# Pair 49's product taken twice in an adaptive-layer and FFN kernel: for its maximum on four 64x64 parts, and again behind the last pair

## The chip, the core and the metric

The kernel runs on one core of a Trainium2 chip. The core has a matrix engine (TensorE, PE in the profile), a vector engine (VectorE, DVE), a scalar engine (ScalarE, ACT), GpSimd (POOL) and SyncE (SP), which here only issues transfers. The engines run their own instruction streams and wait for each other by semaphores. Data lies in SBUF (128 partitions), in PSUM, where TensorE writes, and in the device's memory, reached by DMA. The metric is the device's time for one execution in microseconds (us). Before the change three timed runs gave 354.33, 354.45 and 355.01 us, median 354.45 us.

## What is computed

For each of 128 sequences, x is 64 x 1024 and a 64 x 64 matrix is picked from 16 by an index. y = matrix^T x. Then y is quantized with one scale taken from the maximum of |y| over *all* sequences, multiplied with a quantized 1024 x 1024 weight, scaled back, and bias and x are added.

```python
def cond(x, weights, condition):
    W = weights[condition]
    return jnp.einsum('bct,bcd->bdt', x, W)

def ffn(x, weight, bias):
    input_scale = jnp.maximum(jnp.max(jnp.abs(x)) / FP8_MAX, EPS)
    x_q = jnp.round(jnp.clip(x / input_scale, -FP8_MAX, FP8_MAX))
    weight_scale = jnp.maximum(jnp.max(jnp.abs(weight)) / FP8_MAX, EPS)
    weight_q = jnp.round(jnp.clip(weight / weight_scale, -FP8_MAX, FP8_MAX))
    out_q = jnp.einsum('bsi,oi->bso', x_q, weight_q)
    return (out_q * (input_scale * weight_scale)).astype(x.dtype) + bias

x = x + ffn(cond(x, cond_weights, itok), weight, bias)
```

Since the scale needs the largest y of all, no row can be quantized before every y is known. So there are two passes over x.

## The kernel before

Two sequences make a *pair*: 128 rows of x, 1024 columns of float32, 512 KB. There are 64 pairs.

**First pass** (pairs p = 0 to 63). SyncE loads x of pair p into a ring of eight slots (`load_x`, lines 217 to 224); the load for pair p + 8 goes out when TensorE has finished pair p. GpSimd copies the two 64 x 64 matrices into a block-diagonal `w_sel[:, p % 4, :]` (line 305). TensorE makes y in eight matmuls of 128 x 128 float32, with x as weights and `w_sel` as the moving side, so that y lies transposed, ready to be the weights of the second product (`y_of`, line 359). The profile counts two records for each float32 matmul, so a pair shows 16. ScalarE copies y from PSUM to a slot in SBUF (line 437), VectorE takes the maximum of it (line 483). Fourteen pairs' y are sent out to a scratch array in device memory (`spill`) and fetched again in the second pass (`y_back`). The weight's eight parts are loaded on the way, their maxima taken by VectorE at every second pair from 14 on (line 492), spread over the partitions by a small matmul before pair 32 (`spread_max`, line 339, `W_SCALE_AT`), then rounded by GpSimd (line 312) and clipped by VectorE (line 501) at every second pair from 38 to 52.

The last three pairs, 61, 62 and 63, stay in PSUM (`IN_PSUM`). At the start of the program eight matmuls on a block of ones (line 367), and around the last maximum 5 + 8 matmuls whose result nobody reads (`keep_busy`, line 345), keep TensorE occupied.

**Second pass** (steps n = 0 to 63, in the sequence `order`: 61, 62, 63, 55, 56, ...). ScalarE scales and rounds y to int16 in `x_q[:, n % 2, :]` (line 441, or in three pieces at line 448 for n = 0), once product n - 2, which read that buffer, is done. VectorE clips it to float16 (line 523), TensorE multiplies with the weight in 16 matmuls of 512 columns (line 381), VectorE adds the bias to x (`add_bias`, line 530) and product and x together (`finish`, line 537). VectorE's stream is: finish(n), clip(n + 2), add_bias(n + 1). Product n waits for finish(n - 2) and clip(n). SyncE stores the result and loads x again for later steps (`store`, `load_again`): x of step n mostly goes into the slot of a y that has been rounded, or of a result that has been stored. x of steps 0 and 1 still lies in the ring.

Of the kernel before, what the change touches and what calls it, by code (L numbers as in the profile page):

```python
# [12 lines left out]
P = 128  # L13
# [11 lines left out]
def adaln_ffn_kernel(nc: bass.Bass, x, cond, cond_w, ffn_wt, ffn_b, out):  # L25
# [19 lines left out]

    LAST = PAIRS - RING
    PLACED = LAST - 1
    IN_PSUM = (PAIRS - 3, PAIRS - 2, PAIRS - 1)
    spilled = [13 + 8 * k // 3 for k in range(14)]
    kept = [p for p in range(PLACED) if p not in spilled]  # L50
    N_SPILL = len(spilled)
    assert len(kept) == SLOTS - RING
# [3 lines left out]
    W_SCALE_AT = 32  # L56
# [30 lines left out]
    def x_slot(p):  # L87

        return SLOTS if p == PAIRS - 1 else p % RING

    def y_slot(p):

        return slot_of[p] if p < PLACED else p % RING
# [14 lines left out]
    def y_before(n):  # L108

        return n + 1 if n == N_X else n if n == N_X + 2 else n - 1  # L110

    def x_slot2(n):

        if n < N_X:
            return x_slot(order[n])
        if n >= LAST:
            return x_slot2(n - 16)
        if n in (N_X + 1, N_X + 3):
            return x_slot2((n - N_X) // 2)
        return y_slot2(y_before(n))  # L120
# [15 lines left out]
    with ExitStack() as ctx:  # L136
# [23 lines left out]
        ones = consts[:, P:2 * P]  # L160
        cond_raw = consts[0:1, 2 * P:2 * P + B].bitcast(I32)

# [12 lines left out]
        def y_at(p):  # L175

            return ps_o[:, 1, :] if p == IN_PSUM[0] else ps_y[:, p % 2, :]


# [36 lines left out]
        def _(sp):  # L216
            def load_x(p):
                if p in s_xhalf:
# [5 lines left out]
                sp.dma_start(slots[:, p % RING, :], x_rows[p * P:(p + 1) * P, :]).then_inc(s_xload[p % RING], 16)  # L224

            def spill(p):
                sp.wait_ge(s_ycopy, 2 + p + 1)
# [16 lines left out]
            def load_again(n):  # L244
                if n in (N_X + 1, N_X + 3):
                    sp.wait_ge(s_stored[(n - N_X) // 2], 16)
                elif n >= LAST:
                    sp.wait_ge(s_stored[n % RING], 16 * (n // RING - 1))
                else:
                    sp.wait_ge(s_round, y_before(n) + 1)  # L250
# [327 lines left out]
```

## Time and profile before

| | |
|---|---|
| median of three timed runs | 354.45 us |
| the profiled execution's own time | 357.19 us |
| its span, first to last instruction | 355.4 us |
| TensorE busy | 347.1 us, 98% |
| VectorE busy | 269.3 us, 76% |
| ScalarE busy | 137.4 us, 39% |
| GpSimd busy | 40.5 us, 11% |
| mean granted clock of TensorE | 0.994 of full |

The profile is of one execution, 357.19 us long, 2.74 us over the median of the timed runs. Times are from the start of its span. Busy time of TensorE includes matmuls that wait behind one another in the array, so 98% says that it nearly always had something to do, not that it could not be faster. The rows further down come from its page, from the groups of instructions by line, the timeline, the busy time in chosen stretches, and the transfers with their time from issue to landing.

### The profile page before, as it was taken

The page shows a single profiled execution, that of the slowest core. Times are in us where ns is not written, and L with a number is a line of the kernel's source. Part 1 is how long each engine was busy: PE and PEld are TensorE (multiplying, and loading weights), DVE is VectorE, ACT ScalarE, POOL GpSimd, SP SyncE. Part 2 cuts the span into 40 slices and gives each one's busy share as a digit, 9 for nine tenths or more (in the row PEclk, how much of TensorE's full clock was granted, in tenths as well). Part 3 has the DMA queues.
Part 4 walks back from the last instruction along what each step waited for, and adds up shares of the span by engine and source line. Part 5 has one row for each costly group of instructions (what it writes and reads, how often), then busy time and mean ns, then how long its engine had stood idle before and what let it go on. Part 6 is the DMA issues. An engine that isn't in the chain of part 4 may idle for free.

```text
span 355.4 us, 5569 instructions
## 1 busy us (share of the span) xinstructions
PE 347.1 (98%) x2089; PEld 222.9 (63%) x2089; DVE 269.3 (76%) x288; ACT 137.4 (39%) x128; POOL 40.5 (11%) x144
## 2 busy tenths in 40 slices
PE   7999999999999998899999999999999999999996
PEld 7999999999999943344444444444444444444443
DVE  0566999768786863878778787877878787787876
ACT  1555555555555233132323333232333323233330
POOL 3222222255632000000000000000000000000000
PEclk9999999999999999899999999999999999999999
DMA  7999999999996227799999999999999999999884
GB/s 267 416 408 409 413 415 419 416 416 419 416 419 260 61 87 255 254 310 383 350 369 355 377 362 357 366 357 365 368 361 374 298 309 295 308 309 382 308 289 177
DMA packets 33428, 119.79 MB, mean 337 GB/s; under 512 B 3713, under 2 KB 3970, under 8 KB 33410
## 3 DMA queue, kind: packets, MB, share of 16 engines
q1 hardware_dynamic: 33408, 119.55, 91.1%
q8 instruction: 11, 0.18, 0.2%
q14 instruction: 7, 0.06, 0.0%
q10 hardware_dynamic: 2, 0.00, 0.0%
HBM read 78.64 MB, written 40.89 MB: 336 GB/s over the span
## 4 chain that ended last, share of the span: by engine, by line
PE 86%; DVE 10%; DMA 3%; ACT 1%; issue 0%; SPq 0%; DVEq 0%
PE ps_o L381 60%; PE ps_y L359 24%; DVE y_max L483 6%; DMA slots<-in_x 3%; DVE w_max L492 3%; PE ps_o L359 1%; DVE slots L537 0%; DVE slots L530 0%; ACT x_q L441 0%; PE ps_o L345 0%; ACT slots L437 0%; PE ps_o L339 0%; PE ps_y L418 0%; PE ps_o L418 0%; ACT x_q L448 0%
## 5 line engine op out<-in xcount | busy, mean ns | idle before, releaser
L381 PE MATMUL ps_o<-w_qt,x_q 128*128 128x512 f16 x1016 | 221.2, 381 | 2.7 <-DVE x_q L523 2.7
L381 PEld LDWEIGHTS ps_o<-w_qt,x_q 128*128 128x128 f16 x1016 | 99.6, 98 | 124.2 <-DVE slots L537 3.1
L441 ACT ACTIVATE x_q<-slots,scal 128x1024 int16<-128x1024 f32 x61 | 70.1, 1148 | 145.1 <-PE ps_o L381 145.1
L359 PE MATMUL ps_y<-w_sel,slots 128*128 128x128 f32 x1008 | 115.2, 278 | 0.9 <-DMA slots<-in_x 0.9
L359 PEld LDWEIGHTS ps_y<-w_sel,slots 128*128 128x128 f32 x1008 | 114.9, 195 | 1.1 <-issue 1.1
L537 DVE SCALAR_TENSOR_TENSOR slots<-ps_o,scal,slots 128x1024 f32<-128x1024 f32 (+1 forms) x65 | 82.1, 1263 | 41.9 <-PE ps_o L381 41.5
L483 DVE TENSOR_REDUCE y_max<-slots 128x1 f32<-128x1024 f32 x61 | 74.2, 1220 | 31.6 <-ACT slots L437 31.3
L437 ACT ACTIVATE slots<-ps_y 128x1024 f32<-128x1024 f32 x61 | 62.5, 1024 | 54.1 <-PE ps_y L359 53.3
L530 DVE TENSOR_TENSOR slots<-slots 128x1024 f32<-128x1024 f32 x64 | 77.9, 1219 | 5.3 <-DMA slots<-in_x 5.3
L305 POOL COPY w_sel<-slots 64x64 f32 x128 | 30.2, 236 | 75.0 <-PE ps_y L359 69.1
L523 DVE TENSOR_SCALAR x_q<-x_q 128x1024 f16<-128x1024 int16 x63 | 26.4, 419 | 0.7 <-ACT x_q L441 0.7
L492 DVE TENSOR_REDUCE w_max<-slots 128x1 f32<-128x1024 f32 x8 | 9.7, 1210 | 0.0
L312 POOL TENSOR_SCALAR w_qt<-slots,scal 128x1024 int16<-128x1024 f32 x8 | 9.1, 1139 | 0.8
L367 PE MATMUL ps_o<-x_q 128*128 128x128 f32 x16 | 3.8, 430 | 1.1 <-DVE x_q L476 1.1
L367 PEld LDWEIGHTS ps_o<-x_q 128*128 128x128 f32 x16 | 3.5, 330 | 1.1 <-DVE x_q L476 1.1
L448 ACT ACTIVATE x_q<-ps_o,scal 128x128 int16<-128x128 f32 (+2 forms) x3 | 1.4, 542 | 6.6 <-DVE scal L474 6.6
L501 DVE TENSOR_SCALAR w_qt<-w_qt 128x1024 f16<-128x1024 int16 x8 | 3.5, 437 | 0.0
L345 PE MATMUL ps_o<-w_qt 128*128 128x512 f16 x13 | 3.1, 379 | 0.0
L441 ACT ACTIVATE x_q<-ps_y,scal 128x1024 int16<-128x1024 f32 x2 | 2.2, 1118 | 2.3 <-PE ps_o L381 2.3
L345 PEld LDWEIGHTS ps_o<-w_qt 128*128 128x128 f16 x13 | 1.3, 98 | 1.1
L359 PE MATMUL ps_o<-w_sel,slots 128*128 128x128 f32 x16 | 1.9, 275 | 0.0
L359 PEld LDWEIGHTS ps_o<-w_sel,slots 128*128 128x128 f32 x16 | 1.9, 192 | 0.0
(28 smaller groups left out, 15.0 us busy)
## 6 DMA issues: line engine op xcount, KB each, us to landing
slots<-in_x SPq DMA_DIRECT2D x124, 512.0 KB, 6.6
out<-slots SPq DMA_DIRECT2D x63, 512.0 KB, 6.4
y_dram<-slots SPq DMA_DIRECT2D x14, 512.0 KB, 9.9
slots<-y_dram SPq DMA_DIRECT2D x14, 512.0 KB, 7.4
slots<-in_ffn_wt SPq DMA_DIRECT2D x8, 512.0 KB, 8.9
slots<-in_x SPq DMA_DIRECT2D x4, 256.0 KB, 3.9
slots<-in_cond_w SPq DMA_DIRECT2D x1, 512.0 KB, 3.8
slots<-in_ffn_b SPq DMA_DIRECT2D x1, 512.0 KB, 3.7
```

Source lines behind the costliest of these rows:

```text
L305: last = pool.tensor_copy(w_sel[h * C:(h + 1) * C, q, h * D:(h + 1) * D], w_all[h * C:(h + 1) * C, bass.ds(idx[2 * (q % 2) + h], 1), :] .r ...
L312: pool.tensor_scalar(w_int(c), w_raw(c), scal[:, 0:1], 0.0, ALU.mult, ALU.add).then_inc(s_wint, 1)
L359: last = pe.matmul(y_at(p)[:, c * P:(c + 1) * P], slots[:, x_slot(p), c * P:(c + 1) * P], w_sel[:, p % SELS, :], start=True, stop=True)
L367: pe.matmul(unread[:, 0:P], ones, ones, start=True, stop=True)
L381: return pe.matmul(ps_o[:, buf, half_out], x_q[:, buf, c * P:(c + 1) * P].bitcast(F16), w_qt[:, c, half_out], start=(c == 0), stop=(c == T ...
L437: act.activation(slots[:, slot, :], ps_y[:, p % 2, :], ACT.Copy).then_inc(s_ycopy, 1)
L441: act.activation(x_q[:, n % 2, :], y, ACT.Copy, scale=scal[:, 1:2]).then_inc(s_round, 1)
L483: dve.tensor_reduce(y_max[:, p:p + 1], y, axis=AX_X, op=ALU.max, apply_absolute_value=True).then_inc(s_yred, 1)
L492: link(dve.tensor_reduce(w_max[:, c:c + 1], w_raw(c), axis=AX_X, op=ALU.max, apply_absolute_value=True))
L523: dve.tensor_scalar(x_q[:, n % 2, :].bitcast(F16), x_q[:, n % 2, :], -Q_MAX, Q_MAX, ALU.max, ALU.min).then_inc(s_xq, 1)
L530: dve.tensor_tensor(xn, xn, bias, ALU.add).then_inc(s_biased, 1)
L537: dve.scalar_tensor_tensor(xn, product, scal[:, 2:3], xn, ALU.mult, ALU.add).then_inc(s_fin, 1)
```

## The change

Pair 49 (`TWICE`) no longer has its y copied to SBUF. At its turn TensorE makes y of it only so that VectorE can take its maximum, straight from PSUM: four float32 matmuls of 64 x 64 weights (the matrices, now the weights) by 512 columns of x, each on a quarter of the array (`y_for_max`). x of pair 49 stays in its ring slot; pair 57's x is loaded where y of 49 would have been. GpSimd keeps the two matrices of pair 49 in a block `w_twice` (two more copies of 64 x 64). Behind pair 63 TensorE makes y of pair 49 again, as it is needed, in eight matmuls of the usual form, five ahead of the spreading of the maximum and three behind it. They stand in place of the five and four of the eight unread matmuls; four unread ones stay.

Pair 61 is now copied to SBUF like the others (from PSUM buffer `ps_o`, after VectorE has read it). The second pass runs in the sequence 49, 62, 55, 63, 56, ... Step 2 (pair 55) is rounded and clipped in `w_sel`, which is free by then, so its rounding waits for no product (`x_q_of`, `AHEAD`). x of step 2 is loaded again as soon as that rounding is done, ahead of the first store; x of steps 3 and 4 go into the slots of results 0 and 1.

Two more edits: the first spreading of a maximum moves from before pair 32 to before pair 34 (`W_SCALE_AT`), with the scale computed after pair 33, and the matmuls on ones at the start are ten, not eight.

```diff
-    IN_PSUM = (PAIRS - 3, PAIRS - 2, PAIRS - 1)
+    TWICE = 49
+    N_COPIED = PAIRS - 2
-    W_SCALE_AT = 32
+    W_SCALE_AT = 34
...
     def x_slot(p):
+        if p == TWICE + RING:
+            return slot_of[TWICE]
         return SLOTS if p == PAIRS - 1 else p % RING
...
-    N_PSUM = len(IN_PSUM)
-    N_X = N_PSUM - 1
-    order = list(IN_PSUM) + list(range(PLACED, PAIRS - N_PSUM)) + kept + spilled
+    N_X = 2
+    AHEAD = 2
+    order = [TWICE, PAIRS - 2, PLACED, PAIRS - 1] + list(range(PLACED + 1, N_COPIED)) + kept + spilled
...
     def y_before(n):
-        return n + 1 if n == N_X else n if n == N_X + 2 else n - 1
+        return n if n == AHEAD else n - 1
+
+    def result_before(n):
+        return n - 3 if AHEAD < n <= AHEAD + 2 else n - 16 if n >= LAST else None
...
+        x_q_ahead = w_sel[:, :, :].rearrange("p q d -> p (q d)").bitcast(I16)
+
+        def x_q_of(n):
+            return x_q_ahead if n == AHEAD else x_q[:, n % 2, :]
...
             sp.dma_start(bias, ffn_b.rearrange("(a o) -> a o", a=1).broadcast_to([P, O])).then_inc(s_bias, 16)
+            load_again(AHEAD)
             for n in range(PAIRS - 1):
-                if n == 2:
-                    load_again(n + 2)
-                if 2 <= n < PAIRS - 3:
+                if AHEAD <= n < PAIRS - 3:
                     load_again(n + 3)
                 store(n)
-                if n < 2:
-                    load_again(N_X + n)
+                if n < AHEAD:
+                    load_again(n + 3)
...
+            def y_for_max(p):
+                y_waits(p)
+                for g in range(2):
+                    for h in range(2):
+                        rows, cols, bank = slice(h * C, (h + 1) * C), slice(g * D, (g + 1) * D), slice(h * BANK, (h + 1) * BANK)
+                        last = pe.matmul(ps_y[cols, p % 2, bank], w_sel[rows, p % SELS, h * D:(h + 1) * D],
+                                         slots[rows, x_slot(p), g * BANK:(g + 1) * BANK], start=True, stop=True,
+                                         tile_position=(h * C, g * D))
+                last.then_inc(s_y, 1)
...
-            for _ in range(8):
+            for _ in range(10):
                 pe.matmul(unread[:, 0:P], ones, ones, start=True, stop=True)
...
-            pe.wait_ge(s_wclip, TC)
-            y_of(PAIRS - 1)
-            keep_busy(5)
-            spread_max(1)
-            keep_busy(8).then_inc(s_warm, 1)
+            y_of(PAIRS - 1)
+            for c in range(5):
+                y_chunk(y_twice, TWICE, w_twice, c)
+            pe.wait_ge(s_ycopy, 2 + copies(N_COPIED - 1))
+            spread_max(1)
+            for c in range(5, TC):
+                last = y_chunk(y_twice, TWICE, w_twice, c)
+            last.then_inc(s_y, 1)
+            pe.wait_ge(s_wclip, TC)
+            keep_busy(4).then_inc(s_warm, 1)
...
             def round_y(n, y):
-                act.wait_ge(s_main, n + 1)
-                act.activation(x_q[:, n % 2, :], y, ACT.Copy, scale=scal[:, 1:2]).then_inc(s_round, 1)
+                if n != AHEAD:
+                    act.wait_ge(s_main, n + 1)
+                act.activation(x_q_of(n), y, ACT.Copy, scale=scal[:, 1:2]).then_inc(s_round, 1)
...
-            for p in range(IN_PSUM[0]):
-                dve.wait_ge(s_ycopy, 2 + p + 1)
-                reduce_y(p, slots[:, y_slot(p), :])
+            for p in range(N_COPIED - 1):
+                if p == TWICE:
+                    dve.wait_ge(s_y, RING + p + 1)
+                    reduce_y(p, y_at(p))
+                else:
+                    dve.wait_ge(s_ycopy, 2 + copies(p))
+                    reduce_y(p, slots[:, y_slot(p), :])
```

`y_waits(p)` holds the semaphore waits that stood at the head of `y_of`; for pair 51 it waits for the maximum of pair 49 in place of a copy, since pair 51 writes the same PSUM buffer. `copies(p)` counts the copies up to pair p, one less from pair 49 on.

The next rows are TensorE's stream in the program before, from the last pairs of the first pass to the second pass. `ps_o` and `ps_y` are PSUM, `w_qt` is the quantized weight, `x_q` the rounded y (or the constants kept in its place).

```order
L359 MATMUL ps_o<-w_sel,slots 128x128 x8
L359 MATMUL ps_y<-w_sel,slots 128x128 x16
L345 MATMUL ps_o<-w_qt 128x512 x5
L339 MATMUL ps_o<-x_q,part_max 128x128
L345 MATMUL ps_o<-w_qt 128x512 x8
L381 MATMUL ps_o<-w_qt,x_q 128x512 x128
```

And these are the same place of TensorE's stream in the program after.

```order
L383 MATMUL ps_o<-w_sel,slots 128x128 x8
L383 MATMUL ps_y<-w_sel,slots 128x128 x16
L383 MATMUL ps_o<-x_q,slots 128x128 x5
L362 MATMUL ps_o<-x_q,part_max 128x128
L383 MATMUL ps_o<-x_q,slots 128x128 x3
L368 MATMUL ps_o<-w_qt 128x512 x4
L431 MATMUL ps_o<-w_qt,x_q 128x512 x32
L431 MATMUL ps_o<-w_qt,w_sel 128x512 x16
```

Pair 49's eight matmuls took the place of unread ones on both sides of the spreading, and the third step's product reads `w_sel`.

SyncE's stream at the start of the second pass, in the program before, with what each transfer waits for: it begins with the bias, the stores are those to `out`, the loads of x are of steps 2, 3, 4, 5 and 6.

```order
L267 DMA slots<-in_ffn_b 128x1024 [waits y_done]
L256 DMA out<-slots 128x1024 [waits out_ready]
L251 DMA slots<-in_x 128x1024 [waits y_rounded]
L256 DMA out<-slots 128x1024 [waits out_ready]
L251 DMA slots<-in_x 128x1024 [waits out_stored0]
L251 DMA slots<-in_x 128x1024 [waits y_rounded]
L251 DMA slots<-in_x 128x1024 [waits out_stored1]
L256 DMA out<-slots 128x1024 [waits out_ready]
L251 DMA slots<-in_x 128x1024 [waits y_rounded]
```

The same place after; the loads are again of steps 2 to 6.

```order
L285 DMA slots<-in_ffn_b 128x1024 [waits y_done]
L269 DMA slots<-in_x 128x1024 [waits y_rounded]
L274 DMA out<-slots 128x1024 [waits out_ready]
L269 DMA slots<-in_x 128x1024 [waits out_stored0]
L274 DMA out<-slots 128x1024 [waits out_ready]
L269 DMA slots<-in_x 128x1024 [waits out_stored1]
L269 DMA slots<-in_x 128x1024 [waits y_rounded]
L274 DMA out<-slots 128x1024 [waits out_ready]
L269 DMA slots<-in_x 128x1024 [waits y_rounded]
```

Step 2's load moved ahead of the first store, step 3's ahead of the second store, and the load that waits for result 1 is now step 4's.

## Rows read from the trace of the kernel before

**Rows 1.** The page: the span, and the chain that ended last.
```profile
span 355.4 us, 5569 instructions
...
PE 86%; DVE 10%; DMA 3%; ACT 1%; issue 0%; SPq 0%; DVEq 0%
```

**Rows 2.** Groups by line and shape, whole execution: busy us, mean ns, idle before.
```profile
L381 PE MATMUL ps_o<-w_qt,x_q 128*128 128x512 f16 x1016 | 221.2, 381 | 2.7 <-DVE x_q L523 2.7
...
L537 DVE SCALAR_TENSOR_TENSOR slots<-ps_o,scal,slots 128x1024 f32<-128x1024 f32 x63 | 80.9, 1284 | 41.7 <-PE ps_o L381 41.5
L530 DVE TENSOR_TENSOR slots<-slots 128x1024 f32<-128x1024 f32 x64 | 77.9, 1219 | 5.3 <-DMA slots<-in_x 5.3
...
L523 DVE TENSOR_SCALAR x_q<-x_q 128x1024 f16<-128x1024 int16 x63 | 26.4, 419 | 0.7 <-ACT x_q L441 0.7
```

**Rows 3.** Stretches of the second pass: busy us of each engine, clock, DMA share, GB/s.
```profile
140.90:143.50 2.60, 0.00 (x0) 0.01 (x1) 2.37 (x3) 1.15 (x1) 0.00 (x0) 0.96 0.57 230
143.50:148.70 5.20, 5.18 (x17) 2.08 (x18) 3.98 (x4) 0.00 (x0) 0.00 (x0) 0.69 0.93 314
148.70:350.70 202.00, 202.00 (x938) 91.62 (x937) 162.61 (x176) 66.61 (x58) 0.00 (x0) 1.00 0.96 338
```

**Rows 4.** Timeline, start of the second pass: start us, us, what, idle before and releaser.
```profile
135.17 0.33 SPq L251 DMA_DIRECT2D slots<-in_x  x1
...
140.43 1.23 DVE L530 TENSOR_TENSOR slots<-slots 128x1024 f32<-128x1024 f32 x1 [4.81 <-DMA slots<-in_x]
...
143.49 0.14 PEld L381 LDWEIGHTS ps_o<-w_qt,x_q 128*128 128x128 f16 x2 [3.12 <-DVE slots L537]
```

**Rows 5.** Transfers issued 129 to 133 us, median us to landing.
```profile
out<-slots SPq DMA_DIRECT2D x1, 512.0 KB, 2.6
```

**Rows 6.** Transfers of a window 135.9 to 136.5 us, median us to landing.
```profile
out<-slots SPq DMA_DIRECT2D x1, 512.0 KB, 7.1
slots<-in_x SPq DMA_DIRECT2D x1, 512.0 KB, 7.9
```

**Rows 7.** Transfers issued 142 to 143.3 us, median us to landing.
```profile
slots<-in_x SPq DMA_DIRECT2D x1, 512.0 KB, 4.7
out<-slots SPq DMA_DIRECT2D x1, 512.0 KB, 5.7
```

**Rows 8.** Timeline around the first scale, of a window 60 to 76 us.
```profile
65.29 1.02 ACT L437 ACTIVATE slots<-ps_y 128x1024 f32<-128x1024 f32 x1 [0.76 <-PE ps_y L359]
...
65.91 0.49 PE L339 MATMUL ps_o<-x_q,part_max 128*128 128x128 f32 x2 [0.65 <-DVE part_max L495]
...
68.22 1.02 ACT L437 ACTIVATE slots<-ps_y 128x1024 f32<-128x1024 f32 x1 [1.90 <-PE ps_y L359]
```

**Rows 9.** TensorE's timeline from 0 to 12 us.
```profile
1.13 3.76 PE L367 MATMUL ps_o<-x_q 128*128 128x128 f32 x16 [1.13 <-DVE x_q L476]
5.75 6.47 PE L359 MATMUL ps_y<-w_sel,slots 128*128 128x128 f32 x37 [0.86 <-DMA slots<-in_x]
```

**Rows 10.** Stretches of the first pairs, columns as in rows 3.
```profile
5.75:9.53 3.78, 3.78 (x18) 3.78 (x19) 0.00 (x0) 0.00 (x0) 1.05 (x5) 1.00 0.97 392
9.53:11.69 2.16, 2.16 (x18) 2.16 (x18) 1.10 (x1) 1.02 (x1) 0.46 (x2) 1.00 1.04 425
11.69:13.48 1.79, 1.79 (x18) 1.79 (x17) 0.85 (x2) 1.03 (x2) 0.46 (x2) 1.00 1.02 419
```

**Rows 11.** Transfers issued 50 to 60 us, median us to landing.
```profile
slots<-in_x SPq DMA_DIRECT2D x6, 512.0 KB, 11.2
```

**Rows 12.** VectorE's timeline at pair 48, of a window 96 to 100 us.
```profile
96.86 1.02 ACT L437 ACTIVATE slots<-ps_y 128x1024 f32<-128x1024 f32 x1 [0.74 <-PE ps_y L359]
...
99.06 0.42 DVE L501 TENSOR_SCALAR w_qt<-w_qt 128x1024 f16<-128x1024 int16 x1
```

**Rows 13.** Timeline between the passes, 123.9 to 127 us.
```profile
124.93 1.89 PE L345 MATMUL ps_o<-w_qt 128*128 128x512 f16 x8
...
125.84 1.41 ACT L448 ACTIVATE x_q<-ps_o,scal 128x128 int16<-128x128 f32 x3 [6.58 <-DVE scal L474]
```

More of the change, by code:

```diff
@@ L47, in adaln_ffn_kernel @@
     PLACED = LAST - 1
-    IN_PSUM = (PAIRS - 3, PAIRS - 2, PAIRS - 1)
+    TWICE = 49
+    N_COPIED = PAIRS - 2
     spilled = [13 + 8 * k // 3 for k in range(14)]
-    kept = [p for p in range(PLACED) if p not in spilled]
+    kept = [p for p in range(PLACED) if p not in spilled and p != TWICE]
     N_SPILL = len(spilled)
-    assert len(kept) == SLOTS - RING
+    assert len(kept) == SLOTS - RING - 1
     W_AT = SLOTS - TC
-    W_SCALE_AT = 32
+    W_SCALE_AT = 34
     W_GROUP = 9
@@ L175, in y_at @@
         def y_at(p):
-            return ps_o[:, 1, :] if p == IN_PSUM[0] else ps_y[:, p % 2, :]
+            return ps_o[:, 0, :] if p == N_COPIED - 1 else ps_y[:, p % 2, :]
+        y_twice = ps_o[:, 1, :]
         s_cond = sem("cond_ready")
@@ L217, in load_x @@
             def load_x(p):
+                if p == TWICE + RING:
+                    sp.wait_ge(s_wint, 1 + before[TWICE] - PAIRS + 1)
                 if p in s_xhalf:
@@ L307, in select @@
                                                 .rearrange("p a d -> p (a d)"))
+                    if keep and q == TWICE % SELS:
+                        for h in range(2):
+                            last = pool.tensor_copy(w_twice[h * C:(h + 1) * C, h * D:(h + 1) * D],
+                                                    w_all[h * C:(h + 1) * C, bass.ds(idx[2 * (q % 2) + h], 1), :]
+                                                    .rearrange("p a d -> p (a d)"))
                     last.then_inc(s_sel, 1)
@@ L346, in keep_busy, with y_waits, y_chunk, y_of @@
                 return last
-            def y_of(p):
+            def y_waits(p):
                 pe.wait_ge(s_sel, p + 1)
-                if p not in IN_PSUM:
-                    pe.wait_ge(s_ycopy, p + 1)
-                elif p > IN_PSUM[0]:
-                    pe.wait_ge(s_ycopy, 2 + IN_PSUM[0])
+                if p == N_COPIED - 1:
+                    pe.wait_ge(s_scal, 1)
+                elif p - 2 == TWICE:
+                    pe.wait_ge(s_yred, 2 + TWICE + 1)
+                else:
+                    pe.wait_ge(s_ycopy, 2 + copies(p - 4 if p == PAIRS - 1 else p - 2))
                 if p not in s_xhalf:
                     pe.wait_ge(s_xload[p % RING], 16 * x_count(p))
+            def y_chunk(y, p, weights, c):
+                return pe.matmul(y[:, c * P:(c + 1) * P], slots[:, x_slot(p), c * P:(c + 1) * P],
+                                 weights, start=True, stop=True)
+            def y_of(p):
+                y_waits(p)
                 for c in range(TC):
@@ L358, in y_of @@
                         pe.wait_ge(s_xhalf[p][c // (TC // 2)], 16)
-                    last = pe.matmul(y_at(p)[:, c * P:(c + 1) * P], slots[:, x_slot(p), c * P:(c + 1) * P],
-                                     w_sel[:, p % SELS, :], start=True, stop=True)
+                    last = y_chunk(y_at(p), p, w_sel[:, p % SELS, :], c)
                     if p == PAIRS - 1 and c == TC // 2 - 1:
@@ L386, in product_waits, with product @@
                 pe.wait_ge(s_xq, turn * RING + (r + 1))
-            def product(turn, r):
+            def product(turn, r, weights):
                 product_waits(turn, r)
@@ L425, in _ @@
             act.sem_inc(s_ycopy, 2)
-            for p in range(IN_PSUM[0]):
+            for p in range(N_COPIED):
+                if p == TWICE:
+                    continue
                 slot = y_slot(p)
```

71 lines of the change are left out of this document (39 added, 32 removed).

## The prediction

> **What bounds the kernel now.** I read the page first. The span is 355.4 us and the chain that ended last lies on PE for 86% and on DVE for 10% [rows 1]. So TensorE is the bound, and only what lets it wait or run slowly can move the time. Next I read the second pass by stretches. After the start, 938 matmuls take 202.00 us [rows 3], 0.2154 us each, so a product of 16 takes 3.45 us, and TensorE is never idle there: nothing to gain but by fewer matmuls, and the change keeps all of them. The exception stands just before. From 140.90 to 143.50 us TensorE ran nothing, 2.60 us, and in the 5.20 us behind it the granted clock was 0.69 on the mean, only 17 matmuls were done, and the product took 5.20 us instead of 3.45 [rows 3]. The fall from full to half clock (2.4 to 1.2 GHz) came on the heels of the idle stretch. The stall thus costs 2.60 + 1.75 = 4.35 us.
>
> What caused it is in the timeline: x of step 2 was issued at 135.17 us, after the rounding of step 3, and landed for add_bias at 140.43 us, before which VectorE sat idle for 4.81 us. finish(2) and clip(4) are queued behind that add_bias on VectorE, and product 4 waits for both; it started at 143.49 us [rows 4], so from the start of a late add_bias to TensorE's start are 3.06 us.
>
> Then the first pass. It moves at 1.79 us for a pair [rows 10]. There are two gaps. Before pair 32 TensorE sat 0.65 us for the weight's maximum, then made the spreading matmul, and the next copy by ScalarE came after 1.90 us of idleness instead of 0.76 [rows 8]: 1.14 us lost. At the start the eight matmuls on ones ran from 1.13 us for 3.76 us, and 0.86 us of idleness followed until x arrived at 5.75 us [rows 9]. Pairs 0 and 1 then took 3.78 and 2.16 us against 1.79 [rows 10]. The clock column prints 1.00 there, but the pace of pair 0 is half that of pair 2, so I take it to be at the lower level for about that pair. Together up to 2.36 us are lost.
>
> **The change part by part.** The sum is made against the profiled execution and its span; the profiled execution is 357.19 us long, 2.74 us over the median 354.45, and I take the same difference off the median.
>
> *Step 2 rounded early: -4.35 us.* ScalarE's rounding of step 2 no longer waits for product 0; it ends about 1.15 us after that of step 1, near 129.5 us, and SyncE has nothing ahead of the load, so x of step 2 is issued near 129.5 instead of 135.17 us. Even with the 5.3 us that it took before (135.17 to 140.43) it lands at 134.8, ahead of clip(3), which ends near 135.3. The old stall goes, and the half-speed product with it.
>
> *What is late next: +0.8 us.* The new sequence on SyncE is load 2, store 0, load 3 (waits for result 0 to be stored), store 1, load 4 (waits for result 1), load 5, store 2. Let product 0 start at 126.5 us (below). Product 6 then wants to start at 126.5 + 6 x 3.45 = 147.2 us. Load 3: store 0 goes out near 131.6 us; the row of that store has 2.6 us alone [rows 5], with load 2 in flight somewhat more, so load 3 goes out near 134.8 and lands with the old 5.3 us at 140.1; add_bias(3) can start at 138.8 at the earliest, and product 5, wanted at 143.75, is safe up to a landing at 140.7. It hides under product 3 and 4. Load 4: store 1 goes out at 135.2 and load 4 when it has landed. For the two transfers in a row the rows give from 2.6 + 4.7 = 7.3 us (landing at 142.5, no wait) [rows 5, 7] over 5.7 + 4.7 = 10.4 (landing at 145.7, product 6 at 148.75, wait 1.55) [rows 7] to 7.1 + 7.9 = 15.0, where three and four transfers were in flight at once [rows 6]. In the new sequence only load 3 competes with store 1, so I stay between the first two: 0.8 us. A wait that short I expect not to lower the clock, since the row has a fall only after 2.60 us. Queued behind the waiting load 4 on SyncE are load 5 and stores 2 and 3; load 5 is wanted only after clip(6), near 147, and has room.
>
> *First spreading two pairs later: -0.9 us.* At pair 34 the maximum (ready at 65.85 us, as before) is two pairs old, so the 0.65 us wait goes. Of the 1.14 us the matmul itself stays, 0.22 us (two records at 1.79 / 16 = 0.112). Its reader, the scale on VectorE, now comes after pair 33; GpSimd's roundings that need it follow six pairs later behind a selection, and VectorE has 1.79 - 1.22 us of room in each pair.
>
> *Ten matmuls on ones: -0.8 us.* Bounds: two more at 3.76 / 8 = 0.47 us would end near 5.83, so x's arrival at 5.75 is overrun by at most 0.1 us: +0.1. In the other direction the clock would be up before pair 0, -2.36 us. A cap lies on this: loads issued from 50 to 60 us took 11.2 us to land [rows 11], and a ring of eight allows for about 7 x 1.79 = 12.5 us. The transfers run near their limit there, so TensorE cannot get more than about 1.3 us ahead without waiting for x. Between 0 and -1.3 I take -0.8, nearer to the gain, because no idle time is left before the first pair.
>
> *Pair 49 for its maximum: +0.5 us.* No row shows a float32 matmul on a quarter of the array. A record of 128 columns takes 0.112 us, so 512 columns take 0.447, and eight such records from 0.89 us (all four parts side by side) to 3.58 us (one after the other), against 1.79. But the end is set elsewhere. Pair 51 may start only when VectorE has read pair 49's y out of PSUM. Pair 48's y was done at 96.72 us (0.14 before ScalarE at 96.86), and VectorE is busy with pair 48 and a weight clip until 99.48 us [rows 12]. Its maximum of 1.22 us then ends at 100.7, TensorE starts at 100.8 instead of at 96.72 + 3.58 = 100.3: +0.5 us. That holds for any time of the four parts up to 2.3 us; at 3.58 us it is +1.8 us. The lower end is +0.4, since VectorE's queue doesn't depend on TensorE here. I take +0.5. A rule of the Trainium skill, TensorEngine Tiling (Array Packing), "Key Properties", bears on it: tiles work independently of each other, but changing the tiling mode drains the array. By the first half the four parts cost 0.89 us plus two drains and the sum stays as it is; were they to run in turn, it would be 1.3 us more. No row here decides it.
>
> *Pair 49's second product in place of unread matmuls: -0.35 us.* Five chunks of 0.223 us end with the five unread ones before (1.12 against 1.08 us). Behind the spreading there stood eight unread ones, 1.89 us from 124.93 [rows 13], to 126.82, and the product began at 126.88. Now three chunks (0.67) and four unread (0.94 by 1.89 / 8) end near 126.5. The first piece of the rounded y, from ScalarE at 125.84 [rows 13], was clipped near 126.5, so product 0 can begin then. ScalarE's wait for the last chunk (125.7) is not later than its wait for the scale. If ScalarE is late after all, it is 0.
>
> *At nothing.* ScalarE's copy of pair 61 and the two more copies of GpSimd run beside TensorE; selections are made four pairs ahead, so 0.5 us more are hidden by over 3 us. Pair 57's load waits for a weight part rounded some 8 us earlier. Products, clips and stores are as many as before; finish, add_bias and clip are 1.28 + 1.22 + 0.42 = 2.92 us in a step of 3.45 [rows 2], so VectorE catches up by 0.5 us in each step.
>
> Sum: -4.35 + 0.8 - 0.9 - 0.8 + 0.5 - 0.35 = -5.1 us; 354.45 - 5.1 = 349.3 us.
>
> **The rivals.**
>
> *The parts run in turn.* Everything else as forecast, but the 64x64 parts take 3.58 us: +1.3, 350.6 us. For it: float32 matmuls need two records each, and the records of one part follow each other. Against: the parts lie on different rows, columns and banks.
>
> *The start gains nothing.* The clock rises at its old time, or the lead is lost again to the saturated transfers: +0.8, 350.1 us; with the parts in turn 351.4 us.
>
> *The stall is only moved (slower than before).* Place: product 6, through store 1 and load 4 in sequence. If they take as long as store 1 and load 3 did before, 15.0 us [rows 6], load 4 lands at 150.3, product 6 starts at 153.35, 6.15 us late, and the clock falls again for 1.75 us: 7.9 in place of 0.8, 356.4 us. It decides from where wait and slow clock exceed 0.8 + 5.1 = 5.9 us, that is from a landing of load 4 after 148.3 us, or 13.1 us for both transfers. For it: these are this kernel's own rows from the same place. Against: four transfers lay over each other then.
>
> *A part of that.* With the 10.4 us of [rows 7] plus a clock that falls for a product, 1.55 + 1.75 in place of 0.8: 351.8 us.
>
> **How the numbers follow.** Forecast with its small variants (349.3 +- 0.8) 0.45; start without gain 0.2; parts in turn, alone or with that, 0.13; a wait of product 6 with a clock that falls 0.12; the stall moved whole 0.06; the rest, 0.04, for a larger gain at the start. The low end is 349.3 less the 0.8 of the new wait and 0.9 more at the start, some 347.6; the high end takes in the falling clock of product 6, 352.2. A measurement of this kernel can tell from no change what is over 0.2%, 0.7 us. Slower by more than that: 0.05, the moved stall nearly whole. Within it: 0.05, where the wait of product 6 comes to some 5 us. Faster: 0.90.
>
> **What the profile would show.** Right: no idle stretch of 2.6 us on TensorE behind product 3, a granted clock of 1.00 over the whole second pass, add_bias(2) without an idle time before it, at most a short idle time before add_bias(4); the copy of pair 32 in the usual 1.79 us; pair 0 in less than 3.78 us; before pair 51 TensorE idle for about 0.5 us, released by VectorE; the first product near 126.5 us less what the first pass has gained. Wrong: the lower clock anywhere from 140 to 160 us, four parts of over 2.3 us, x arriving late in the ring between pairs 20 and 32, or VectorE idle for x for more than 2 us before step 4.

## The result: some 1.5 to 2 us where 5.1 were forecast

Fifteen executions each (those of the kernel before include the three from ahead of the change), the changed kernel takes 352.48 us (352.18 to 353.30) and the kernel before 354.00 us (352.66 to 356.68). The ratio is 0.9954, with a 95% interval from 0.9935 to 0.9974. It is faster, by 1.5 us of 354.0 or by 2.0 us against the three runs on which the forecast stood (354.45). The forecast was 349.3 us, with a range to 352.2: too much gain by some 3 us.

The two profiles, however, say nearly what was forecast. The span went from 355.4 us [rows 1] to 350.6 us, 4.8 us less. These are the page's lines of the kernel after: span, busy share of TensorE, and the chain that ended last.

```profile
span 350.6 us, 5580 instructions
...
PE 344.2 (98%) x2092; PEld 221.3 (63%) x2092; DVE 269.2 (77%) x288; ACT 137.2 (39%) x128; POOL 41.3 (12%) x147
...
PE 92%; DMA 5%; DVE 1%; issue 0%; SPq 0%; ACT 0%; POOL 0%; POOLq 0%; ACTq 0%
```

DVE's share in the chain fell from 10% [rows 1] to 1%, and DMA's rose to 5%: the first pass is now followed back, in part, to loads of x.

In the second pass the stall is gone. This is the timeline of the kernel after around the steps in question: start, us, engine and line, what, idle time before and its releaser.

```profile
129.04 0.33 SPq L269 DMA_DIRECT2D slots<-in_x  x1
...
131.36 0.34 SPq L274 DMA_DIRECT2D out<-slots  x1
...
134.00 0.33 SPq L269 DMA_DIRECT2D slots<-in_x  x1
...
136.75 23.47 PE L431 MATMUL ps_o<-w_qt,x_q 128*128 128x512 f16 x108
...
139.24 1.64 SPq L269 DMA_DIRECT2D slots<-in_x  x2
...
142.79 1.22 DVE L590 TENSOR_TENSOR slots<-slots 128x1024 f32<-128x1024 f32 x1 [0.77 <-DMA slots<-in_x]
...
146.28 1.23 DVE L590 TENSOR_TENSOR slots<-slots 128x1024 f32<-128x1024 f32 x1 [0.54 <-DMA slots<-in_x]
```

TensorE's line at 136.75 us runs for 23.47 us and has no idle time before it. x of step 2 went out at 129.04 us where it was 135.17 [rows 4], and no add_bias waits at the place of the row at 140.43 us [rows 4]. What is left is 0.77 us before step 4's add_bias and 0.54 before step 5's, both hidden. The granted clock over that stretch and the rest is 1.00:

```profile
125.00:150.00 25.00, 24.94 (x119) 11.32 (x118) 19.12 (x27) 9.17 (x10) 0.00 (x0) 1.00 0.67 229
150.00:348.00 198.00, 197.59 (x924) 90.15 (x922) 159.06 (x174) 64.31 (x56) 0.00 (x0) 1.00 0.96 342
```

Columns are those of [rows 3]; the 1.00 before the DMA share is the granted clock, where the row of 143.50 to 148.70 us had 0.69.

So two questions stand: why the executions that were timed show less than half of what the two profiled ones show, and which terms of the sum were wrong besides.

### The profile page after: what moved, and what is told of

Same layout as the page of the kernel before. It is cut to its first block, busy times and chain, and to the rows that moved or that the text cites. A ratio compares the mean times of both kernels' runs of the same rounds, so it can differ in the third digit from the quotient of the medians.

```text
span 350.6 us, 5580 instructions
## 1 busy us (share of the span) xinstructions
PE 344.2 (98%) x2092; PEld 221.3 (63%) x2092; DVE 269.2 (77%) x288; ACT 137.2 (39%) x128; POOL 41.3 (12%) x147
## 4 chain that ended last, share of the span: by engine, by line
PE 92%; DMA 5%; DVE 1%; issue 0%; SPq 0%; ACT 0%; POOL 0%; POOLq 0%; ACTq 0%
PE ps_o L431 63%; PE ps_y L383 27%; DMA slots<-in_x 5%; PE ps_o L383 1%; DVE y_max L539 0%; ACT slots L491 0%; PE ps_y L402 0%; PE ps_y L468 0%; PE ps_o L368 0%; PE ps_o L468 0%; SPq L240 0%; POOL w_sel L323 0%; DVE slots L597 0%; PE ps_o L362 0%; SPq L250 0%
## 5 line engine op out<-in xcount | busy, mean ns | idle before, releaser
L431 PE MATMUL ps_o<-w_qt,x_q 128*128 128x512 f16 x1000 | 216.2, 379 | 0.1
L431 PEld LDWEIGHTS ps_o<-w_qt,x_q 128*128 128x128 f16 x1000 | 97.8, 98 | 118.3 <-PE ps_o L368 0.6
L496 ACT ACTIVATE x_q<-slots,scal 128x1024 int16<-128x1024 f32 x60 | 68.9, 1148 | 138.4 <-PE ps_o L431 138.4
L383 PE MATMUL ps_y<-w_sel,slots 128*128 128x128 f32 x992 | 112.8, 276 | 2.2 <-POOL w_sel L323 1.2
L383 PEld LDWEIGHTS ps_y<-w_sel,slots 128*128 128x128 f32 x992 | 111.7, 192 | 3.8 <-issue 2.1
L539 DVE TENSOR_REDUCE y_max<-slots 128x1 f32<-128x1024 f32 x60 | 73.0, 1220 | 31.3 <-ACT slots L491 31.0
L431 PE MATMUL ps_o<-w_qt,w_sel 128*128 128x512 f16 x16 | 3.6, 379 | 0.0
L431 PEld LDWEIGHTS ps_o<-w_qt,w_sel 128*128 128x128 f16 x16 | 1.6, 98 | 1.9
L539 DVE TENSOR_REDUCE y_max<-ps_y 128x1 f32<-128x1024 f32 x2 | 2.4, 1221 | 0.2 <-PE ps_y L383 0.2
L383 PE MATMUL ps_o<-x_q,slots 128*128 128x128 f32 x16 | 2.1, 275 | 0.0
## 6 DMA issues: line engine op xcount, KB each, us to landing
y_dram<-slots SPq DMA_DIRECT2D x14, 512.0 KB, 11.2
```

The lines of the kernel that those rows point to most:

```text
L383: return pe.matmul(y[:, c * P:(c + 1) * P], slots[:, x_slot(p), c * P:(c + 1) * P], weights, start=True, stop=True)
L431: return pe.matmul(ps_o[:, buf, half_out], weights[:, c * P:(c + 1) * P].bitcast(F16), w_qt[:, c, half_out], start=(c == 0), stop=(c == TC ...
L496: act.activation(x_q_of(n), y, ACT.Copy, scale=scal[:, 1:2]).then_inc(s_round, 1)
L539: dve.tensor_reduce(y_max[:, p:p + 1], y, axis=AX_X, op=ALU.max, apply_absolute_value=True).then_inc(s_yred, 1)
```

## The experiments

Every kernel was timed in one of three sessions beside the kernel before, whose executions with a full clock had medians of 354.26, 354.10 and 354.41 us in them. The kernel after was not timed in these sessions again, so a difference to its 352.48 us goes from one session to another.

### How long the kernel before is, execution by execution

First the kernel before, unchanged, was run again.

> The kernel before, unchanged, to read another of its executions. Profiles say the change took 4.8 us off the span (355.4 to 350.6), the timed runs say 1.5 (354.0 to 352.48). Theory A (the profiled execution of before was a long one: the stall before product 4 and the half-clock product behind it vary from execution to execution): the new profile is shorter, its span near 352 to 353, with a stall of under 1.5 us after product 3 and little or no lowered clock; the single executions scatter over 3 us or more, and those with a mean granted clock below 1.0 are the long ones. Theory B (the stall of 2.6 us and the clock are there each time, and timed executions lose the gain in another place): every execution has a clock of 0.99 and the profile has the 2.6 us again.

It took 354.98 us (353.21 to 357.04); its new profile has a span of 351.9 us, 3.5 us under the one that the forecast was read from. This is its timeline: TensorE at the start and at the stall, and VectorE's late add_bias.

```profile
1.13 3.44 PE L367 MATMUL ps_o<-x_q 128*128 128x128 f32 x16 [1.13 <-DVE x_q L476]
5.70 2.02 PE L359 MATMUL ps_y<-w_sel,slots 128*128 128x128 f32 x16 [1.13 <-POOL w_sel L305]
8.26 3.92 PE L359 MATMUL ps_y<-w_sel,slots 128*128 128x128 f32 x33 [0.53 <-DMA slots<-in_x]
...
141.52 8.79 PE L381 MATMUL ps_o<-w_qt,x_q 128*128 128x512 f16 x40 [1.88 <-DVE x_q L523]
...
138.43 1.23 DVE L530 TENSOR_TENSOR slots<-slots 128x1024 f32<-128x1024 f32 x1 [4.04 <-DMA slots<-in_x]
```

And the two stretches, the stall and the product behind it, columns as in [rows 3]:

```profile
139.60:141.50 1.90, 0.04 (x1) 0.01 (x1) 1.80 (x4) 1.15 (x1) 0.00 (x0) 1.00 0.94 373
141.50:145.00 3.50, 3.48 (x17) 1.61 (x18) 3.40 (x4) 0.00 (x0) 0.00 (x0) 1.00 0.93 301
```

The stall is 1.88 us, not 2.66 (and not under 1.5, as I had written), and the product behind it ran in 3.5 us at a granted clock of 1.00. The start differs too: the same eight matmuls on ones took 3.44 us instead of 3.76, and pair 0 took 2.02 us where it had 3.78 [rows 10]. The kernel can start fast or slowly and leave its stall with or without a fall of the clock, and the profile before had shown the slower of both.

How frequent they are is read from the granted clock that each timed execution lists. Of 81 executions of the unchanged kernel in three sessions:

| mean granted clock | executions | us, lowest to highest | median |
|---|---|---|---|
| 0.999 or 1.000 | 59 | 352.93 to 355.45 | 354.20 |
| 0.995 | 22 | 354.93 to 357.48 | 356.85 |

Of the 15 executions of the kernel after, none lies below 0.999. The profiled execution of before, 357.19 us at 0.994, belongs to the second row, about one in four. The medians of the two rows are 2.65 us apart, which is more than the half clock costs: from product 4 to the end of the span it is 211.9 us in the profile before and 210.4 us in the second one, 1.5 us. So the executions of the second row are longer in something else too, perhaps by a longer stall; only the two profiles can be looked into, and there the stall is 0.8 us longer as well.

Theory A, that the profiled execution was an unusually long one, is what the numbers bear out in its main part, against theory B, that the stall and the slow clock were there in full each time. That the clock falls *because* of the idle stretch was tested by filling it.

```diff
             for r in range(1, RING):
+                if r == 4:
+                    for _ in range(9):
+                        pe.matmul(ps_y[:, 0, 0:BANK], w_qt[:, 0, 0:P], w_qt[:, 0, BANK:], start=True, stop=True)
                 product(0, r)
```

> The kernel before with nine unread matmuls of 512 columns (1.94 us) put right ahead of product 4, into a PSUM buffer that is free there, so that they fill the time in which TensorE waits for step 2's x. Nothing else changes. Theory A (in a part of the executions the idle stretch lets the clock fall, and these are the executions above 355.8 us with a mean clock of 0.995, 14 of 63 so far): no execution with 0.995 any more, none above 355.5 us, the lower ones as before (353 to 355), median up to 0.3 us lower. Theory B (the clock falls for another reason, or these executions are long for another reason): the group of 356 to 357 us stays, one in four or five.

Measured: 354.48 us (353.73 to 355.56) in twelve executions, none with a clock under 0.999; in the same session 8 of 18 executions of the kernel before had 0.995 and reached 357.28 us. The ratio of 0.9981 [0.9956, 1.0006] doesn't separate the medians, and against the executions of the kernel before with a full clock (354.41 us) nothing is gained: product 4 begins no earlier, 15.86 us behind product 0 where the second profile has 15.87. But the upper group is gone. The timeline has TensorE's rows at that place, and the stretch behind it has the full clock:

```profile
140.62 2.11 PE L408 MATMUL ps_y<-w_qt 128*128 128x512 f16 x9
142.66 13.54 PE L381 MATMUL ps_o<-w_qt,x_q 128*128 128x512 f16 x62
```

```profile
142.00:146.00 4.00, 4.00 (x20) 1.71 (x19) 3.90 (x6) 0.00 (x0) 0.00 (x0) 1.00 0.97 312
```

That bears out theory A: without the idle stretch the clock didn't fall. With it, the clock fell in some executions and not in others. Two profiles with nearly the same stretch show both outcomes: 1.88 us above without a fall, and 1.98 us with one in the kernel before with the first spreading moved (below). Whether its length decides is not shown: 2.66 us was followed by a fall too, and 1.76 us (the kernel before with ten matmuls at the start) was not. These are the stall of 1.98 us and the product behind it, columns as in [rows 3]:

```profile
140.50:142.50 2.00, 0.03 (x1) 0.01 (x1) 1.90 (x4) 1.15 (x1) 0.00 (x0) 1.00 1.03 391
142.50:147.70 5.20, 5.18 (x17) 2.06 (x18) 3.75 (x4) 0.00 (x0) 0.00 (x0) 0.67 0.95 339
```

### The start alone

```diff
-            for _ in range(8):
+            for _ in range(10):
                 pe.matmul(unread[:, 0:P], ones, ones, start=True, stop=True)
```

> The kernel before with ten instead of eight matmuls on ones at the start, nothing else. If the start is worth what the profiles show (pair 0's copy at 7.62 instead of 9.53 us) and the first pass keeps it: 1.9 us faster, ratio 0.995. If the transfers and the weight's maximum on VectorE take it back, as the profile after suggests (lead 1.7 us until pair 30, less behind): 0.5 to 1.2 us. If it does nothing, because the clock rises at its own time: ratio 1.000.

Measured 353.63 us against 354.36 (before in that session), ratio 0.9977 [0.9946, 1.0008]: 0.7 us by the medians, not separated from nothing by its interval. Of the executions with a full clock alone the medians are 353.41 (nine) and 354.26 us, 0.85 us apart. The reverse, in the kernel after:

```diff
-            for _ in range(10):
+            for _ in range(8):
```

> The kernel after with eight matmuls on ones at the start again. In the four profiles of kernels with eight, or ten, of them the clock rose before pair 0 in all with ten and in one of three with eight. If that is the rule, a good half of the executions get slower by up to 1.5 us: median 0.7 us over the kernel after, 353.2, and the executions scatter over 2 us instead of 1.1. If the scatter of the kernel before comes from the stall alone: median 352.5 and the scatter of the kernel after.

Measured 352.95 us (352.27 to 353.68), 0.5 us over the kernel after. Its profile has the slow start, with 0.71 us idle before pair 0, and still ends the first pass only 0.9 us late. The scatter did not widen to the 2 us that I had set down for it: 1.4 us. So most of the scatter of the kernel before, 4.5 us, is something that the changed kernel lacks, as the stall and the clock are.

In the profiles a fast start is worth more than these medians. In the two profiles of the kernel before, pair 0's copy by ScalarE starts at 9.53 us after the slow start and at 7.76 after the fast one, 1.8 us earlier, and the first product at 126.88 and at 125.65 us:

```profile
125.65 13.99 PE L381 MATMUL ps_o<-w_qt,x_q 128*128 128x512 f16 x64
```

So 1.2 us arrive at the second pass, and 0.9 in the kernel after. The times gain less, and a reason for it is that the kernels with eight matmuls start fast in some executions too, as in the second profile; in how many is open. Where lead is lost is seen at pair 1, 0.53 us above, and at pair 31, for which x lands late in the kernel after and in the second profile of the kernel before.

```profile
62.23 5.77 PE L383 MATMUL ps_y<-w_sel,slots 128*128 128x128 f32 x48 [0.45 <-DMA slots<-in_x]
```

```profile
62.67 2.02 PE L359 MATMUL ps_y<-w_sel,slots 128*128 128x128 f32 x16 [0.43 <-DMA slots<-in_x]
```

The first line is TensorE's timeline of the kernel after, the second that of the kernel before with the fast start. Loads issued from 50 to 60 us took 12.4 us to land in the kernel after, against 11.2 [rows 11]:

```profile
slots<-in_x SPq DMA_DIRECT2D x6, 512.0 KB, 12.4
```

### The first spreading

```diff
-    W_SCALE_AT = 32
+    W_SCALE_AT = 34
```

> The kernel before with the first spreading before pair 34 instead of 32, nothing else. As I predicted it: 0.9 us faster. By what the profile after shows (GpSimd waits for the weight's scale before it selects the matrices of pair 36, and TensorE then waits 0.5 to 0.8 us for GpSimd): 0.1 to 0.3 us faster, with TensorE idle before pair 36, released by GpSimd.

Alone it shows no gain in the times: 354.40 against 354.36 us, ratio 1.001 [0.9983, 1.0037]. I had counted 0.9, which the interval excludes; a gain of up to 0.6 us it leaves open. The profile shows 0.3: by ScalarE's copies the lead over the profile before is 0.89 us at pair 35 (72.77 against 73.66) and 0.33 at pair 36 (75.11 against 75.44), and it is 0.33 still at pair 60. This is TensorE's row at pair 36, 0.29 us late for GpSimd:

```profile
72.94 44.93 PE L359 MATMUL ps_y<-w_sel,slots 128*128 128x128 f32 x400 [0.29 <-POOL w_sel L305]
```

These are rows of GpSimd, VectorE and TensorE in the kernel after at pair 36, where more is lost.

```profile
70.81 0.17 DVE L530 RECIPROCAL scal<-scale 128x1 f32<-128x1 f32 x1
...
71.52 0.23 POOL L323 COPY w_sel<-slots 64x64 f32 x1 [6.58 <-DVE scal L530]
...
72.30 0.94 PE L383 MATMUL ps_y<-w_sel,slots 128*128 128x128 f32 x6 [0.51 <-POOL w_sel L323]
```

GpSimd copied nothing for 6.58 us, released by the reciprocal at 70.81 us, the weight's scale. `pool.wait_ge(s_scal, 1)` stands ahead of the selection for pairs 36 to 39, not behind it. TensorE then waited 0.51 us for the matrices of pair 36, 0.78 us of lead gone by ScalarE's copies of it (75.44 us before, 74.47 after, where pair 35 had 73.66 and 71.91). The wait belongs to the rounding of the weight alone. Moved there, in the kernel after:

```diff
-            pool.wait_ge(s_scal, 1)
             for k in range(TC // 2):
                 select(W_GROUP + k, keep=TWICE // SELS == W_GROUP + k)
+                if k == 0:
+                    pool.wait_ge(s_scal, 1)
```

> The kernel after, but GpSimd waits for the weight's scale only behind the selections for pairs 36 to 39, right before it rounds the first weight part. Theory A (the gain of the moved spreading is eaten by GpSimd's wait): TensorE no longer idles before pair 36, the lead of 1.75 us that pair 35 has over the profile before is kept at pair 36 (0.97 without the edit), 0.7 us faster than the kernel after, 351.8 us. Theory B (the transfers are saturated there and take the lead back in another place): the same time as the kernel after, with TensorE waiting for x in the ring instead.

Measured 351.97 us (351.74 to 351.99), ratio 0.9914 [0.9880, 0.9947], 0.5 us under the kernel after by the medians. TensorE runs from the spreading to pair 49 in one piece:

```profile
68.03 0.39 PE L363 MATMUL ps_o<-x_q,part_max 128*128 128x128 f32 x2
68.26 26.96 PE L384 MATMUL ps_y<-w_sel,slots 128*128 128x128 f32 x240
```

### Pair 49

The rows of the kernel after at pair 49, TensorE and VectorE:

```profile
95.72 1.09 PE L402 MATMUL ps_y<-slots,w_sel 64*64 64x512 f32 x8
...
97.01 2.02 PE L383 MATMUL ps_y<-w_sel,slots 128*128 128x128 f32 x16 [0.20 <-issue]
...
98.08 0.42 DVE L561 TENSOR_SCALAR w_qt<-w_qt 128x1024 f16<-128x1024 int16 x1
98.42 1.22 DVE L539 TENSOR_REDUCE y_max<-ps_y 128x1 f32<-128x1024 f32 x1
...
99.73 18.10 PE L383 MATMUL ps_y<-w_sel,slots 128*128 128x128 f32 x160 [0.70 <-POOL w_sel L323]
```

The four 64x64 parts took 1.09 us together, close to the 0.89 us of all side by side and far from 3.58. Behind them stand 0.20 us of idleness. Pair 51 begins at 99.73 us after 0.70 us of idleness. The row names GpSimd as releaser, but the maximum of pair 49 ended at 99.64, and pair 51 waits for that too. Three kernels tell the candidates apart. The usual eight matmuls in place of the four parts:

```diff
-                    y_for_max(p)
+                    y_of(p)
```

> The kernel after, but y of pair 49 is made for its maximum by the usual eight matmuls over the whole array instead of four on quarters of it. The four parts took 1.09 us for 1.79 us. Since pair 51 waits for VectorE in either case (ready at 99.64 us by the profile after): same time as the kernel after within 0.2 us, ratio to before 0.995. If the 0.2 us before pair 50 and the switch of tiling cost something: 0.1 to 0.3 us faster than the kernel after. If the parts gain what they save: 0.7 us slower.

Measured: median 352.76 us, lowest 352.33. One of the eleven executions took 2068.02 us, a single outlier that nothing here explains; without it the highest is 353.19. Against 352.48 that is 0.3 us more, within the scatter of 1 us of each kernel. The profile says why: these are TensorE's rows from pair 36 to pair 51 in this kernel.

```profile
72.69 27.07 PE L383 MATMUL ps_y<-w_sel,slots 128*128 128x128 f32 x240 [0.51 <-POOL w_sel L323]
100.12 18.10 PE L383 MATMUL ps_y<-w_sel,slots 128*128 128x128 f32 x160 [0.37 <-issue]
```

From pair 36 to pair 51 it is 27.43 us, as in the kernel after (72.30 to 99.73). So the 0.7 us that the parts save on TensorE come to nothing at pair 51. There is no idle time before pair 50 here, so the 0.20 us belong to the four parts. Next, VectorE's clip of weight part 5 behind pair 49 (with the moved wait of GpSimd):

```diff
-        return 38 + 2 * c
+        return 38 + 2 * c + (38 + 2 * c == TWICE - 1)
```

> The same, and VectorE clips weight part 5 after pair 49's maximum instead of before it. If pair 51 waits for VectorE (not for GpSimd, whom the profile names, nor for the four parts): pair 51 starts 0.4 us earlier, 0.4 us faster than with the first edit alone, 351.4 us. If it waits for a selection by GpSimd or for the array to change its tiling, nothing changes.

Measured 351.59 us, ratio 0.9906 [0.9872, 0.9941], 0.4 us under the kernel with the first edit alone. VectorE now begins pair 49 at 97.62 us, right behind pair 48, and TensorE's idle time before pair 51 is 0.36 us.

```profile
97.62 1.22 DVE L540 TENSOR_REDUCE y_max<-ps_y 128x1 f32<-128x1024 f32 x1
...
98.93 5.26 PE L384 MATMUL ps_y<-w_sel,slots 128*128 128x128 f32 x45 [0.36 <-POOL w_sel L323]
```

Last, pair 49's maximum ahead of pair 48's (again with the moved wait of GpSimd):

```diff
-            for p in range(N_COPIED - 1):
+            for p in [*range(TWICE - 1), TWICE, TWICE - 1, *range(TWICE + 1, N_COPIED - 1)]:
...
-                    pe.wait_ge(s_yred, 2 + TWICE + 1)
+                    pe.wait_ge(s_yred, 2 + TWICE)
```

> The kernel after with GpSimd's wait for the scale moved as in the kernel with that edit alone (351.97 us), and VectorE taking the maximum of pair 49 ahead of pair 48's. Pair 51 then waits only for TensorE's own work: no idle time of 0.36 to 0.70 us before it. If VectorE's queue was the whole cost: 0.6 us faster than with the first edit alone, 351.4 us or somewhat less, and some 0.2 us faster than the version that moves the clip (351.59). If something else holds pair 51, the same as that version.

```profile
94.78 1.09 PE L403 MATMUL ps_y<-slots,w_sel 64*64 64x512 f32 x8
96.07 20.06 PE L384 MATMUL ps_y<-w_sel,slots 128*128 128x128 f32 x176 [0.20 <-issue]
```

TensorE runs from pair 50 to 60 without a gap, so VectorE's queue was all that held pair 51. The time is 351.62 us (350.61 to 352.03), ratio 0.9896 [0.9859, 0.9932]. Its median is not below that of the clip's version, 351.59, and the executions scatter more than the two differ: that the idle time is gone the profile shows, that it is worth 0.2 us over the clip's version the times don't. Both are 0.9 us under the kernel after by their medians. The last one's interval (up to 0.9932) lies wholly below that of the kernel after (from 0.9935), so it beats the kernel after as well as the kernel before.

### The stall brought back

```diff
-                    sp.wait_ge(s_round, y_before(n) + 1)
+                    sp.wait_ge(s_round, y_before(n) + 1 + (n == AHEAD))
```

> The kernel after, but x of step 2 is loaded only when step 3 is rounded, as before: the stall alone is brought back. Theory A (the stall is short in most executions): some 0.5 to 2 us slower than the kernel after, and a spread of 3 us between executions. Theory B (the stall costs 4.35 us each time): 4 us slower than the kernel after, 356.5 us, with a mean granted clock of 0.99.

Measured 358.17 us (357.60 to 359.65), 5.7 us over the kernel after, more than either theory gave. VectorE's rows show why it was no clean undoing: not one add_bias waits, but three.

```profile
139.43 1.23 DVE L590 TENSOR_TENSOR slots<-slots 128x1024 f32<-128x1024 f32 x1 [3.68 <-DMA slots<-in_x]
...
144.99 1.23 DVE L590 TENSOR_TENSOR slots<-slots 128x1024 f32<-128x1024 f32 x1 [2.61 <-DMA slots<-in_x]
...
149.52 1.23 DVE L590 TENSOR_TENSOR slots<-slots 128x1024 f32<-128x1024 f32 x1 [1.59 <-DMA slots<-in_x]
```

The late load 2 stands ahead of store 0 in SyncE's stream, store 0 ahead of load 3, store 1 ahead of load 4. Each of the three waited for the one before. It is the chain that I had set up as the rival on the other side, brought about from its first link, and it makes the kernel 3.8 us slower than the one before. It also shows that the new sequence works only if step 2's load goes out early. TensorE's idle stretches are 1.52, 1.94 and 0.92 us here. These are the first two:

```profile
142.53 3.61 PE L431 MATMUL ps_o<-w_qt,x_q 128*128 128x512 f16 x16 [1.52 <-DVE x_q L583]
148.08 2.10 PE L431 MATMUL ps_o<-w_qt,x_q 128*128 128x512 f16 x9 [1.94 <-DVE x_q L583]
```

The profiled execution has a mean clock of 1.00, but three of the six executions have 0.995, with 358.35 to 359.65 us: with the stall the lower clock is back.

## Why the prediction was wrong, point by point

**The stall, -4.35 us: right in mechanism, wrong in size.** The load, the queue on VectorE behind it and the disappearance of both are as written. But 2.60 + 1.75 us were read from one execution. In the second profile the stall is 1.88 us and there is no slow product, as in most executions: 59 of 81 kept their clock. (The slow product was sized a little high too: its row has 17 matmuls, and it cost 1.5 us and not 1.75.) The sign of it was on the table: the profiled execution was 2.74 us over the median. The prediction says "I take the same difference off the median", that is, it assumed that the 2.74 us lay outside the stages it priced. The kernel after, profiled at 352.32 us, has a median of 352.48, so it has no such difference. The 2.74 us were part of the stall, the clock and the start themselves, and I subtracted from the median what the median did not hold. This is the step that failed, by 2.5 us.

**What is late next, +0.8 us: too much.** Store 1 took 4.4 us and load 4 took 3.5 us to land, 7.9 together, at the short end of the bounds (7.3 to 15.0).

```profile
out<-slots SPq DMA_DIRECT2D x1, 512.0 KB, 4.4
...
slots<-in_x SPq DMA_DIRECT2D x1, 512.0 KB, 3.5
```

The idle times of 0.77 and 0.54 us on VectorE stayed behind a product of 3.45 us, in this execution and, by the narrow scatter, in the others. The rival in which the stall is only moved (356.4 us) did not come.

**The spreading, -0.9 us: wrong.** In the kernel before by itself it is 0.3 us in the profile and none in the times. The gap of 0.65 us went, but the prediction says of GpSimd's roundings that they "follow six pairs later behind a selection". The code has the wait ahead of the selection, and the selection is what TensorE needs first. The gap, too, was read from one execution: in the second profile of the kernel before TensorE doesn't wait for the maximum at all.

**The start, -0.8 us: right in size.** 0.7 us by the one experiment, 0.5 by its reverse. x is late for pair 31 in the profile, as the cap by the saturated transfers has it, but it takes only a part of the 1.9 us; eight matmuls were enough for a fast start in the second profile of the kernel before, which is another reason for a smaller gain.

**Pair 49, +0.5 us: right in mechanism.** By ScalarE's copies the lead over the profile before falls from 0.97 us (pair 48) to 0.37 us (pair 51), 0.6 us, held by VectorE's queue. The four parts ran side by side: 1.09 us for eight records of at least 0.447 us. Behind them TensorE was idle for 0.20 us, and not where the usual eight matmuls stood in their place. The Trainium skill, TensorEngine Tiling (Array Packing), "Key Properties", says that tiles work independently of each other and that a change of the tiling mode drains the array. The trace agrees with the first. The 0.20 us fit the second; that they are the drain is not shown.

**Unread matmuls replaced, -0.35 us: too much.** From pair 60's copy to the first product it is 8.51 us (117.87 to 126.38) and was 8.64 (118.24 to 126.88): 0.13 us. These are the last unread matmuls and the first product of the kernel after:

```profile
125.29 1.03 PE L368 MATMUL ps_o<-w_qt 128*128 128x512 f16 x4
...
126.38 7.08 PE L431 MATMUL ps_o<-w_qt,x_q 128*128 128x512 f16 x32
```

It starts right behind the last unread matmul, as before. The spreading began 6.46 us after pair 60's copy (124.33 us), behind the fifth chunk, where it had begun after 6.37 us (124.61): 0.1 us later than I had taken it. The four unread matmuls ran to 126.32 us, 8.45 us after that copy, where I had taken 8.26 (118.24 to 126.5).

With the sizes that the runs showed the sum is -1.9 + 0 + 0 - 0.6 + 0.6 - 0.1 = -2.0 us against executions with a full clock, 354.20 to 352.2, where 352.48 was measured; with the 0.3 us of the spreading it is 351.9. The 4.8 us between the two profiles come apart with the second profile of the kernel before. It is 3.5 us shorter than the first: 1.2 by the fast start, 0.8 by the shorter stall, 1.5 by the clock. None of that is the change. The other 1.3 us are: the stall of 1.9 us gone, and the first product begun 0.7 us later (126.38 against 125.65). So held against an execution that also starts fast, the changed first pass is the longer one. By ScalarE's copies it is 0.5 us ahead at pair 35, 0.25 us behind at pair 36, where TensorE waits for GpSimd, and 0.86 us behind at pair 51.

The chances were wrong in the same way: none of the rivals was "the profiled execution is not the usual one", though the two numbers stood side by side.

## What to carry to other kernels

Before a stall is priced from a profile, hold the profiled execution against the median of the timed runs: if it is longer, the excess may be the very stall, and only the median can be gained from. If a wait is moved to a later value, look at what stands behind the same wait on the other engines, not only at the operation that needs the value. An idle stretch of 2 us in TensorE's work can cost nearly as much again through the clock (1.5 us here), in some executions and not in others, and a few unread matmuls in it took that part away.

## What the hardware showed that was not expected

- Whether the half clock follows the idle stretch changes from execution to execution: 22 of 81 executions of one program. Profiles with 1.98 and 2.66 us of idleness show it, those with 1.76 and 1.88 us do not. None of the kernels that leave no such stretch had it, in 57 executions, nor had the one with it filled, in twelve; the kernel with a stall brought back had it in three of six.
- The pace at the start differs for the same instructions: pair 0 took 2.02 us in one execution and 3.78 us in another of the same kernel. The granted clock prints 1.00 for the slow one [rows 10], so that it is the lower clock is a reading of the pace.
- Four float32 matmuls of 64 x 64 by 512 on the four quarters of the array took 1.09 us, for 1.79 us of the eight of 128 x 128 by 128 that do the same work.
